# Projections of q and k in five fp32r passes of exact high and low parts, instead of two fp32 matmuls

## Chip, cores, metric

One core of a Trainium2 chip. The metric is the time of one execution on the device, in microseconds (us). Engines are named as in the profile: PE is TensorE (PEld its weight loads), DVE is VectorE, ACT is ScalarE, POOL is GpSimd, SP is SyncE, whose queue issues most of the DMAs.

## What is computed

A small language-model tower over B = 16 sequences of T = 256 tokens, D = 192 features: embeddings with a time encoding and a layer norm, one attention layer with relative positions, one feed-forward layer with routed class tokens. The change touches the projections of the attention layer:

```python
h = embed(...)                                    # (16, 256, 192), layer norm inside
x = layernorm(h)
q, k, v = (x @ qkv_w.T + qkv_b) by head           # 12 heads of 16
attn = softmax((q @ k.T + q . rel_emb) * scale)   # rel_pos clipped to +-16
h = h + (attn @ v) @ out_w.T + out_b
h = h + ffn(layernorm(h))
```

## The kernel before

The program has three stages on each engine: an opening (time encoding, gathers of the embedding tables by POOL, weights), the attention stage, and the feed-forward stage. All order is written out by hand; engines meet by semaphores.

The attention stage is a pipeline over sequences. `phase_b` calls `body(b, ...)` for b = -2 to 16, and a body is 12 slots, k = 0 to 11, one per head. In body b the heads of sequence b are transposed and summed (`now`), sequence b+1 gets its scores and part of its projections (`ahead`), and sequence b+2 its normalised rows and their transposes (`ahead2`); sequence b-1 gets its output projection (`before`). Bodies 1 to 4 are written out, bodies 5 to 12 are a hardware loop of four pairs (an odd body, then an even one), bodies 13 to 16 are written out again. `norms` puts the embedding's layer norm of later sequences on DVE: one sequence in each of bodies 1 to 4, and in the loop two sequences per pair, in slots 3, 4, 8, 11 of the odd body and 0, 1, 4 of the even one.

What the change touches, for each sequence u:

- DVE, k = 5: `xn_rows(u)` writes the normalised rows xn (L856), 192 columns for each of two tiles.
- PE, k = 7: four transposes (L1320, L1322) of xn into PSUM bank WB; ACT copies them to `xTs` (L639, L640).
- PE, k = 11 of one body, and k = 2 and k = 3 of the next: `projected` (L1221), each slot two blocks of 128 output rows, each block two fp32 matmuls over the two halves of the 192 features. The profile has an fp32 matmul as two records, so a slot is 8 records ("x8"), and a sequence 24. These three are called groups below.
- DVE and ACT empty the groups into qT (L936, L956) and kT.
- PE, k = 9: `outputs(b, r, 1)` writes bank WB, so it waits until the transposes there have been read (`xT_ready`).
- The groups at k = 11 and k = 3 write bank WB too, and wait for `oT` (L1001), which DVE makes in k = 10 and k = 2.

DVE's scores work (`sums`, L908) runs four heads ahead of PE's transposes and is released by PE's `scores` (L1212) at k = 0, 4 and 8.

SP's queue stores the relative terms of a group of heads and reads them back as windows (`store_terms`, `windows`); for sequence 0 that comes first, then two large loads (w1, w2), then sequence 1.

In the opening DVE waits for ten loads (`attn_in`) before its step 8 of 18, makes `g_sel`, and PE then folds the scale and the head layout into the weights of q (L1193), which ACT copies to `wq`.

Of the kernel before, what the change touches and what calls it, by code (L numbers as in the profile page):

```python
# [40 lines left out]
P = 128  # L41
# [39 lines left out]
KROWS = ONE_LO + 1  # L81

# [37 lines left out]
def tower(nc, io):  # L120
    with ExitStack() as ctx:
# [39 lines left out]
        g_sel = late[:, 2 * D:2 * D + 2 * NH * ROW].rearrange("p (t h r) -> p t h r", t=2, h=NH)  # L161
        at = 2 * D + 2 * NH * ROW
        wq_n = late[:, at:at + 2 * (D + 1)].rearrange("p (t d) -> p t d", t=2)
# [30 lines left out]
        right = late_part(2, 2, LAST)  # L194
        sq = late_part(2, NB + 2 * NCLS)
# [11 lines left out]
        with ExitStack() as during_b:  # L207
# [6 lines left out]
            wq = sb_b("wq", [P, 2, NH * ROW])  # L214
            wk = sb_b("wk", [P, 2, NH * ROW])
# [17 lines left out]
            oT = sb_b("oT", [P, 2, GRP, T])  # L233
# [15 lines left out]
            "g_ready", "wq_psum", "wq_ready", "relbd_ready", "blocks_in",  # L249
# [19 lines left out]
        TV0, WQ0 = 0, 0  # L269
        S0, T0, UB, WB = 0, HG, HG + 2, HG + 3  # L270
# [103 lines left out]
        def _(sp):  # L374
# [19 lines left out]
            for dst, name in ((g_sel[:, :, :, :], "g_sel"),  # L394
                              (g_blk[:, :, :], "g_blk"), (rel_hd[:, :, :], "rel_hd"),
                              (wq_n[:, :, :], "wq_n"), (wk[:, :, :], "wk"), (wv[:, :, :], "wv"),
# [67 lines left out]
        def _(pool):  # L464
# [8 lines left out]
            chain(pool.memset(wq[LAST:P, 1, :], 0.0))  # L473
# [65 lines left out]
        def _(act):  # L539
# [25 lines left out]
            act.wait_ge(s["zeroed"], 2)  # L565
            act.wait_ge(s["wq_psum"], 1)
            act.activation(wq[:, 0, :], psum[:, WQ0, 0:NH * ROW], ACT.Copy)
            act.activation(wq[0:LAST + 1, 1, :], psum[0:LAST + 1, WQ0 + 1, 0:NH * ROW], ACT.Copy)\
                .then_inc(s["wq_ready"], 1)

            def slot(b, r, k, now, before, ahead, ahead2):
# [64 lines left out]
                if ahead2 and k == 7:  # L636
                    u = b + 2
                    act.wait_ge(s["xT_psum"], u + 1)
                    act.activation(xTs[:, r, 0, :], psum[:, WB, 0:T], ACT.Copy)  # L639
                    act.activation(xTs[0:LAST, r, 1, :], psum[0:LAST, WB, T:2 * T], ACT.Copy)\  # L640
                        .then_inc(s["xT_ready"], 1)

# [12 lines left out]
            def x_high(b):  # L655
                act.wait_ge(s["x_cuts"], b + 1)
# [78 lines left out]
        def _(dve):  # L735
# [145 lines left out]
            last.then_inc(s["relbd_ready"], 1)  # L881
            for b in range(8, 13):
                step(b)

            dve.wait_ge(s["norm_in"], 32)
            for b in range(13, B + 2):
                step(b)
                if b in (13, 14, 15, 16):
                    embedded(0, 1, 2 * (b - 13))
                    embedded(0, 1, 2 * (b - 13) + 1)  # L890

            def xn_rows(b):

                wait(dve, s["xT_psum"], b)
                normalise([xn[:, c, 0:D] for c in range(TC)], b).then_inc(s["xn_ready"], 1)
# [24 lines left out]
            def slot(b, r, k, now, before, ahead, ahead2):  # L920
# [37 lines left out]
                if ahead2 and k == 5:  # L958
                    xn_rows(b + 2)
                if before and k == 7:  # L960
# [15 lines left out]
                if isinstance(b, int) and b == B - 3 and k in (3, 6, 10):  # L976
                    t = (3, 6, 10).index(k)
                    if t == 0:
                        dve.wait_ge(s["ffn_in"], 64)
                        dve.wait_ge(s["blocks_in"], 32)  # L980
                        dve.tensor_copy(x_lo[LAST:P, 1, :], xT[LAST:P, 1, :])
# [43 lines left out]
            def x_parts(b):  # L1025
# [3 lines left out]
                dve.wait_ge(s["x_cuts"], b + 1)  # L1029
# [139 lines left out]
        def _(pe):  # L1169
# [21 lines left out]
            for bank, lo, hi in ((WQ0, 0, P), (WQ0 + 1, P, D + 1)):  # L1191
                for t in range(2):
                    last = mm(psum[0:hi - lo, bank, 0:NH * ROW], wq_n[:, t, lo:hi],  # L1193
# [3 lines left out]
            pe.wait_ge(s["wq_ready"], 1)  # L1197
# [20 lines left out]
            def projected(bank, column, w, at, ru):  # L1218

                for t in range(2):  # L1220
                    last = mm(psum[:, bank, column * T:(column + 1) * T],  # L1221
                              w[:, t, at * P:(at + 1) * P], xTs[:, ru, t, :],
                              start=t == 0, stop=t == 1)
# [11 lines left out]
            def slot(b, r, k, now, before, ahead, ahead2):  # L1235
# [25 lines left out]
                if ahead and k == 2:  # L1261
# [3 lines left out]
                    projected(UB, 0, wq, 2, 1 - r)  # L1265
                    projected(UB, 1, wk, 0, 1 - r).then_inc(s["qk_psum"], 1)
                if ahead and k == 3:
# [4 lines left out]
                    projected(WB, 0, wk, 1, 1 - r)  # L1272
                    projected(WB, 1, wk, 2, 1 - r).then_inc(s["qk_psum"], 1)
# [6 lines left out]
                if now and k in (5, 9):  # L1280
# [7 lines left out]
                    elif ahead2:  # L1288
                        pe.wait_ge(s["xT_ready"], b + 3)
# [331 lines left out]
```

## Time and profile before

| | |
|---|---|
| median of 3 runs | 631.37 us (630.69 to 634.24) |
| the profiled execution | 632.04 us, span 630.0 us |
| mean granted TensorE clock | 0.971 |
| busy in the span | PE 88%, DVE 70%, ACT 65%, POOL 36% |
| attention stage, bodies -2 to 15 | about 52 to 472 us |
| one pair of bodies of the loop | 47.2 us |

A sum is made against the profiled execution: its 630.0 us of span, and 2.04 us around it that no row shows. The change in a run's median is taken to be the same number of us.

### The profile page before, as it was taken

To read this page: it belongs to the slowest core of one execution; us is meant where nothing else is said; L and a number is where in the kernel's file an instruction comes from. 1 tells how busy PE (TensorE), PEld (TensorE's weight loads), DVE (VectorE), ACT (ScalarE), POOL (GpSimd) and SP (SyncE) were. 2 spreads that over 40 slices of the span, in tenths; PEclk is the share of its full clock that TensorE was granted. 3 is DMA by queue.
4 is the path that set the end of the run, shared out by engine and by line. 5 is a ranking of instruction groups with operands and counts; after the bars stand their busy time and mean duration, and the time that the engine had idled before them with its cause. 6 is when DMAs were issued, how large, how long until landed. Compare 5 with 4: busy or idle time off the path is not lost.

```text
span 630.0 us, 15269 instructions
## 1 busy us (share of the span) xinstructions
PE 553.1 (88%) x4482; PEld 452.6 (72%) x4482; DVE 440.7 (70%) x1775; ACT 408.6 (65%) x1301; POOL 223.7 (36%) x156
## 2 busy tenths in 40 slices
PE   2355588799999899999999999999877989999996
PEld 1013366677777677787787787778667779999995
DVE  6693787898798888688788788788945553444423
ACT  3662278588888588888888888888953252333320
POOL 8567757777667767677000000050000000000001
PEclk9996799899999899999999999999988998999999
DMA  1734676666656556666322222222165000000001
GB/s 31 170 40 66 102 181 109 103 109 104 103 103 109 84 104 104 101 108 105 69 60 55 61 60 55 58 64 60 34 251 193 14 20 18 24 24 24 24 25 30
DMA packets 89396, 49.77 MB, mean 79 GB/s; under 512 B 60108, under 2 KB 88428, under 8 KB 88952
## 3 DMA queue, kind: packets, MB, share of 16 engines
q1 hardware_dynamic: 70648, 36.42, 21.5%
q0 software_dynamic: 18688, 12.67, 15.9%
q8 instruction: 23, 0.38, 0.3%
q14 instruction: 37, 0.30, 0.2%
HBM read 33.39 MB, written 15.58 MB: 78 GB/s over the span
## 4 chain that ended last, share of the span: by engine, by line
PE 64%; DVE 20%; issue 5%; DMA 5%; SPq 4%; ACT 2%; DVEq 0%
PE psum L1221 11%; PE psum L1407 10%; PE psum L1242 9%; PE psum L1390 8%; PE psum L1212 7%; PE psum L1360 5%; DVE prob L908 4%; PE psum L1304 3%; PE psum L1229 3%; DMA rel_terms<-r_sb 2%; PE psum L1340 2%; PE psum L1365 2%; SPq L426 2%; DVE bn L819 1%; DVE shared L764 1%
## 5 line engine op out<-in xcount | busy, mean ns | idle before, releaser
L583 ACT ACTIVATE prob<-prob,smin 128x256 f32<-128x256 f32 x384 | 190.2, 501 | 0.1
L908 DVE CUSTOM_DVE_ANT_0 prob<-psum,near 128x256 f32<-128x256 f32 x384 | 142.7, 419 | 36.3 <-PE psum L1212 31.4
L1242 PE MATMUL psum<-ident,prob 128*128 128x128 f32 x768 | 116.7, 276 | 6.6 <-DVE late L930 5.0
L1242 PEld LDWEIGHTS psum<-ident,prob 128*128 128x128 f32 x768 | 91.9, 142 | 19.6 <-issue 6.6
L596 ACT ACTIVATE late<-psum 128x512 f32<-128x512 f32 x128 | 74.9, 586 | 12.7 <-PE psum L1242 12.0
L583 ACT ACTIVATION_READ_ACCUMULATOR prob<-prob,smin 128x1 f32 x384 | 74.3, 194 | 0.0
L719 ACT ACTIVATE late<-psum 128x512 f32<-128x512 f32 x48 | 28.2, 598 | 64.9 <-PE psum L1390 64.8
L1407 PE MATMUL psum<-shared,late 128*128 128x192 f32 x384 | 67.0, 332 | 0.0
L1407 PEld LDWEIGHTS psum<-shared,late 128*128 128x128 f32 x384 | 63.7, 194 | 0.7 <-issue 0.7
L500 POOL DMA_INDIRECT h<-in_npi,idx x32 | 49.6, 1551 | 32.4 <-DMA h<-in_word,idx 31.5
L1390 PE MATMUL psum<-x_hi,w_hi 128*128 128x256 f32 x192 | 54.8, 302 | 5.5 <-DVE x_lo L1031 4.5
L500 POOL DMA_INDIRECT h<-both_rows,idx x32 | 49.7, 1555 | 23.4 <-DMA h<-in_posi,idx 20.4
L1212 PE MATMUL psum<-kT,qT 32*128 32x256 f32 x768 | 56.0, 406 | 1.2 <-DVE smin L908 1.1
L500 POOL DMA_INDIRECT h<-in_word,idx x32 | 49.8, 1556 | 15.8 <-DVE h L771 6.7
L500 POOL DMA_INDIRECT h<-in_posi,idx x32 | 49.5, 1548 | 15.1 <-DMA h<-in_npi,idx 12.4
L1221 PE MATMUL psum<-xTs,wq 128*128 128x256 f32 x192 | 50.2, 400 | 4.5 <-DVE oT L1001 2.9
L1390 PE MATMUL psum<-x_lo,w_hi 128*128 128x256 f32 x192 | 52.5, 291 | 0.0
L1360 PE MATMUL psum<-late,v 128*32 128x256 f32 x768 | 51.4, 385 | 0.0
L1221 PE MATMUL psum<-xTs,wk 128*128 128x256 f32 x192 | 48.4, 391 | 2.7 <-DVE oT L1001 2.7
L647 ACT ACTIVATE o_sb<-psum 128x256 f32<-128x256 f32 x48 | 18.4, 383 | 43.6 <-PE psum L1365 43.6
L930 DVE COPY late<-psum 128x512 f32<-128x512 f32 x64 | 44.0, 687 | 3.3 <-PE psum L1242 3.1
L1212 PEld LDWEIGHTS psum<-kT,qT 32*128 32x128 f32 x768 | 35.5, 188 | 10.9 <-issue 8.8
(174 smaller groups left out, 997.4 us busy)
## 6 DMA issues: line engine op xcount, KB each, us to landing
rel_terms<-r_sb SPq DMA_DIRECT2D x48, 252.0 KB, 2.2
near<-rel_terms SPq DMA_DIRECT2D x384, 24.0 KB
near<-in_win SPq DMA_DIRECT2D x1, 3840.0 KB, 13.0
wout<-in_wout SPq DMA_DIRECT2D x1, 2880.0 KB, 10.8
out_y<-h SPq DMA_DIRECT2D x16, 96.0 KB
out_y<-h SPq DMA_DIRECT2D x16, 91.5 KB
shared<-in_w SPq DMA_DIRECT2D x1, 1152.0 KB, 6.5
shared<-in_w SPq DMA_DIRECT2D x1, 576.0 KB, 8.4
```

The lines of the kernel that those rows point to most:

```text
L500: pool.indirect_dma_start(out=h[:, tile, :], out_offset=None, in_=tables[j], in_offset=bass.IndirectOffsetOnAxis(ap=idx[:, j, tile:tile + ...
L583: ins = act.activation(prob[:, m, c, :], prob[:, m, c, :], ACT.Exp, bias=smin[:, m, c:c + 1], scale=-1.0, accum_out=rsum[:, g, c, hg:hg + 1])
L596: act.activation(pT[:, k // HG, k % HG, :, :] .rearrange("p s t -> p (s t)"), psum[:, T0 + k % 2, :], ACT.Copy).then_inc(s["pT_act"], 1)
L719: act.activation(gT[:, r, 2 * j:2 * j + 2, :].rearrange("p n t -> p (n t)"), psum[:, 3 * r + j, :], ACT.Gelu).then_inc(s["f_ready"], 1)
L908: last = dve.tensor_tensor_reduce(prob[:, m, c, :], psum[:, S0 + hg, c * T:(c + 1) * T], rel[:, g, c, hg, REL_AT[c]:REL_AT[c] + T], 1.0, B ...
L930: dve.tensor_copy(pT[:, k // HG, k % HG, :, :] .rearrange("p s t -> p (s t)"), psum[:, T0 + k % 2, :])\
L1212: last = mm(psum[:, S0 + hg, c * T:(c + 1) * T], qT[at:at + ROW, ru, g, c * P:(c + 1) * P], kT[at:at + ROW, ru, g, :], start=True, stop=Tr ...
L1221: last = mm(psum[:, bank, column * T:(column + 1) * T], w[:, t, at * P:(at + 1) * P], xTs[:, ru, t, :], start=t == 0, stop=t == 1)
L1242: last = nc.tensor.transpose(psum[:, T0 + k % 2, t * T + c * P:t * T + (c + 1) * P], prob[:, k % RING, c, t * P:(t + 1) * P], ident[:, :])
L1360: mm(psum[k * ROW:(k + 1) * ROW, WB, 0:T], v1[:, r, t, HG * g + k, :], pT[:, g, k, t, :], start=t == 0, stop=t == 1, tile_position=(0, k * ...
L1390: last = mm(psum[:, 3 * r + j, k * T:(k + 1) * T], w, x, start=m == 0, stop=m == len(passes) - 1)
L1407: last = mm(psum[:, 7, c * D:(c + 1) * D], gT[:, r, n, c * P:(c + 1) * P], w2[:, n, :], start=n == 0, stop=n == HT - 1)
```

## The change

The weights of q and k and the transposed rows x are split exactly into a high part (12 low bits of the word masked off) and a low part (the difference), both fp32r. A block of a projection is then five fp32r matmuls instead of two fp32 ones: high by high, high by low, low by high for the first 128 features, and two that hold the last 64 features, the high and low parts stacked on the 128 partitions. The feed-forward stage does this already (`first`, L1390, and DVE's L1027, L1030, L1031, ACT's L657).

The core of the diff:

```diff
             def projected(bank, column, at):
+                n = slice(at * P, (at + 1) * P)
+                passes = ((w_hi[:, 0, n], x_hi[:, 0, :]), (w_hi[:, 0, n], x_lo[:, 0, :]),
+                          (w_lo[:, n], x_hi[:, 0, :]), (w_hi[:, 1, n], x_hi[:, 1, :]),
+                          (w_hi[0:KROWS, 2, n], x_lo[0:KROWS, 1, :]))
+                for m, (w, x) in enumerate(passes):
+                    last = mm(psum[:, bank, column * T:(column + 1) * T], w, x,
+                              start=m == 0, stop=m == len(passes) - 1)
-                for t in range(2):
-                    last = mm(psum[:, bank, column * T:(column + 1) * T],
-                              w[:, t, at * P:(at + 1) * P], xTs[:, ru, t, :], ...)
...
+            # ACT, opening (before: two copies of 384 columns to wq)
+            act.wait_ge(s["qk_cuts"], 1)
+            act.activation(w_hi[:, :, K_COLS], k_cut, ACT.Copy).then_inc(s["qk_highs"], 1)
             act.wait_ge(s["wq_psum"], 1)
+            act.activation(q_raw, psum[:, WQ0:WQ0 + 3, 0:HALF], ACT.Copy)\
+                .then_inc(s["wq_copied"], 1)
+            act.wait_ge(s["qk_cuts"], 2)
+            act.activation(w_hi[:, :, Q_COLS], q_cut, ACT.Copy).then_inc(s["qk_highs"], 1)
...
+            # DVE, opening
+            weights_cut(k_cut, k_raw)                 # ahead of step 8
             for b in range(8, 13):
                 step(b)
...
+            weights_low(K_COLS, k_cut, k_raw, 1)      # behind the last step
+            dve.wait_ge(s["wq_copied"], 1)
+            weights_cut(q_cut, q_raw)
+            dve.wait_ge(s["blocks_in"], 32)
+            dve.tensor_copy(x_lo[LAST:P, 1, :], xT[LAST:P, 1, :])
+            weights_low(Q_COLS, q_cut, q_raw, 2)
...
             def xn_rows(b):
+                normalise([xn[:, c, 0:D] for c in range(TC)], b)
+                normalise([xn[:, c, D:2 * P] for c in range(TC)], b, slice(P, D))\
+                    .then_inc(s["xn_ready"], 1)
...
+                # DVE
+                if ahead2 and k == 8:
+                    dve.wait_ge(s["xT_ready"], u + 1)
+                    dve.tensor_scalar(x_cut[...].bitcast(I32), psum[:, WB, :].bitcast(I32), MASK,
+                                      None, ALU.bitwise_and).then_inc(s["x_cuts"], 1)
+                if ahead2 and k == 9:
+                    dve.tensor_tensor(x_lo[:, 0, :], xTs[:, r, 0, :], x_cut[:, 0, :], ...)
+                    dve.tensor_tensor(x_lo[0:LAST, 1, :], xTs[0:LAST, r, 1, :], ...)\
+                        .then_inc(s["x_lows"], 1)
...
+                # ACT
+                if ahead2 and k == 9:
+                    act.wait_ge(s["x_cuts"], u + 1)
+                    act.activation(x_hi[:, :, :], x_cut[:, :, :], ACT.Copy)\
+                        .then_inc(s["x_highs"], 1)
...
                     elif ahead2:                      # PE, k == 9
-                        pe.wait_ge(s["xT_ready"], b + 3)
+                        pe.wait_ge(s["x_cuts"], b + 3)
...
                 if ahead2 and k == 11:                # PE
-                    pe.wait_ge(s["xT_ready"], u + 1)
+                    pe.wait_ge(s["x_highs"], u + 1)
+                    pe.wait_ge(s["x_lows"], u + 1)
...
-            for bank, lo, hi in ((WQ0, 0, P), (WQ0 + 1, P, D + 1)):
+            for x in range(3):                        # PE, opening: 3 banks instead of 2
```

The raw weights of k are loaded as 128x1152 instead of 128x768 (576 KB for 384 KB), those of q as 128x768 instead of 128x386 (384 KB for 193 KB). The transposes of k = 7 have 128 columns of xn each, where two of four had 64. oT moves from its own memory to the shared area, the copy of L981 moves from body 13 to the opening, and POOL no longer clears part of wq.

Where the order changes, first on DVE, from the end of the opening's steps to the first emptied projection. Before:

```order
L771 TENSOR_TENSOR h<-shared 128x384
L856 TENSOR_SCALAR xn<-h,mean,rstd 128x192 x2
L936 TENSOR_TENSOR qT<-psum,q_mask 128x512
L956 TENSOR_TENSOR qT<-psum,q_mask 128x256
L819 BN_STATS bn<-h 128x6 x2
```

And after the change, at the same place ("late" is the area that holds the raw weights, "shared" here is x_cut):

```order
L786 TENSOR_TENSOR h<-shared 128x384
L904 TENSOR_TENSOR w_lo<-late 128x384
L907 TENSOR_TENSOR w_hi<-late 64x384
L907 TENSOR_TENSOR w_hi<-late 1x384
L899 TENSOR_SCALAR late<-late 128x1152
L925 CAST x_lo<-xTs 64x256
...
L871 TENSOR_SCALAR xn<-h,mean,rstd 128x192 x2
L871 TENSOR_SCALAR xn<-h,mean,rstd 128x64 x2
L1003 TENSOR_SCALAR shared<-psum 128x512
L1011 TENSOR_TENSOR x_lo<-xTs,shared 128x256
L1013 TENSOR_TENSOR x_lo<-xTs,shared 64x256
L974 TENSOR_TENSOR qT<-psum,q_mask 128x512
```

Eight instructions (the "..." stands for a second L904 and two L907) have come between the last step and xn, and five more between xn and qT.

Second, DVE in slots 8 and 9 of body 2, which is written out. Before:

```order
L964 TENSOR_TENSOR h<-psum,h 128x384
L930 COPY late<-psum 128x512
L908 ISA prob,smin<-psum,near 128x256
L908 ISA smin 128x1
...
L930 COPY late<-psum 128x512
L908 ISA prob,smin<-psum,near 128x256
```

After:

```order
L1020 TENSOR_TENSOR h<-psum,h 128x384
L968 COPY late<-psum 128x512
L1003 TENSOR_SCALAR shared<-psum 128x512
L946 ISA prob,smin<-psum,near 128x256
L946 ISA smin 128x1
...
L968 COPY late<-psum 128x512
L1011 TENSOR_TENSOR x_lo<-xTs,shared 128x256
L1013 TENSOR_TENSOR x_lo<-xTs,shared 64x256
L946 ISA prob,smin<-psum,near 128x256
```

The cut stands ahead of the next head's scores work, and the two subtractions ahead of the one after; behind both stands oT of k = 10 (L1001, now L1054).

Third, PE, the group of k = 11 in body -1, with its neighbours. Before:

```order
L1229 MATMUL psum<-rel_bd,qT 128x128 x2
L1340 MATMUL psum<-wv,xTs 128x192 x4
L1221 MATMUL psum<-xTs,wq 128x256 x4
L1242 MATMUL psum<-ident,prob 128x128 x4
L1212 MATMUL psum<-kT,qT 128x256 x8
```

After, the same group:

```order
L1396 MATMUL psum<-wv,xTs 128x192 x4
L1278 MATMUL psum<-x_hi,w_hi 128x256
L1278 MATMUL psum<-x_lo,w_hi 128x256
L1278 MATMUL psum<-x_hi,w_lo 128x256
L1278 MATMUL psum<-x_hi,w_hi 128x256
L1278 MATMUL psum<-x_lo,w_hi 128x256
...
L1298 MATMUL psum<-ident,prob 128x128 x4
L1265 MATMUL psum<-kT,qT 128x256 x8
```

Four fp32 instructions (8 records) have become ten fp32r ones, of which the second five are left out here; the group's place among its neighbours is the same.

## Rows read from the trace of the kernel before

**Rows 1.** Page, part 4: the chain that ended last, by engine.
```profile
PE 64%; DVE 20%; issue 5%; DMA 5%; SPq 4%; ACT 2%; DVEq 0%
```

**Rows 2.** A loop pair: us; busy of PE, PEld, DVE, ACT, POOL; PEclk; DMA.
```profile
289.08:336.26 47.18, 46.94 (x421) 37.57 (x421) 38.02 (x165) 40.52 (x146) 8.19 (x6) 1.00 0.34 72
```

**Rows 3.** Timeline of PE, start and length: around 304 and around 560 us.
```profile
304.27 1.89 PE L1221 MATMUL psum<-xTs,wq 128*128 128x256 f32 x8
306.00 0.60 PE L1242 MATMUL psum<-ident,prob 128*128 128x128 f32 x4
...
560.39 0.28 PE L1390 MATMUL psum<-x_lo,w_hi 128*128 128x256 f32 x1
560.50 0.28 PE L1390 MATMUL psum<-x_hi,w_lo 128*128 128x256 f32 x1
```

**Rows 4.** DVE by line and shape: xcount | busy us, mean ns | idle before.
```profile
L930 DVE COPY late<-psum 128x512 f32<-128x512 f32 x64 | 44.0, 687 | 3.3 <-PE psum L1242 3.1
L771 DVE TENSOR_TENSOR h<-shared 128x384 f32<-128x384 f32 x16 | 8.8, 552 | 0.1
L1027 DVE TENSOR_SCALAR shared<-xTs 128x512 int32<-128x512 int32 x16 | 6.8, 427 | 31.4 <-ACT xTs L651 31.4
L1030 DVE TENSOR_TENSOR x_lo<-xTs,shared 128x256 fp32r<-128x256 f32 x16 | 6.8, 426 | 0.6
L856 DVE TENSOR_SCALAR xn<-h,mean,rstd 128x64 f32 x20 | 5.3, 311 | 0.0
L983 DVE TENSOR_SCALAR shared<-shared 128x768 int32<-128x768 int32 x3 | 1.7, 556 | 0.0
```

**Rows 5.** ACT by line and shape, the same columns.
```profile
L558 ACT ACTIVATE shared<-shared 128x764 f32<-128x764 f32 x16 | 14.0, 875 | 11.8 <-DVE shared L764 11.8
```

**Rows 6.** Page, parts 2 and 6: GB/s in 40 slices of 15.75 us; a large load.
```profile
GB/s 31 170 40 66 102 181 109 103 109 104 103 103 109 84 104 104 101 108 105 69 60 55 61 60 55 58 64 60 34 251 193 14 20 18 24 24 24 24 25 30
near<-in_win SPq DMA_DIRECT2D x1, 3840.0 KB, 13.0
```

**Rows 7.** The chain in order of time (start, us), opening and first bodies.
```profile
24.25 5.66 DMA q_mask<-in_q_mask
84.95 8.82 DMA rel_terms<-r_sb
104.48 4.05 DMA near<-rel_terms
```

**Rows 8.** Timeline of PE where the clock is low or PE waits for oT.
```profile
54.76 3.67 PE L1221 MATMUL psum<-xTs,wq 128*128 128x256 f32 x8 [0.73 <-ACT xTs L640]
115.75 3.36 PE L1221 MATMUL psum<-xTs,wk 128*128 128x256 f32 x8 [1.73 <-DVE oT L1001]
207.67 3.07 PE L1221 MATMUL psum<-xTs,wq 128*128 128x256 f32 x8 [1.82 <-DVE oT L1001]
336.26 1.99 PE L1221 MATMUL psum<-xTs,wk 128*128 128x256 f32 x8 [0.24 <-DVE oT L1001]
```

**Rows 9.** Timeline of DVE, body 2, k = 4 to k = 10: first and last row.
```profile
145.11 0.42 DVE L908 CUSTOM_DVE_ANT_0 prob<-psum,near 128x256 f32<-128x256 f32 x1 [2.27 <-PE psum L1212]
156.46 0.42 DVE L1001 TENSOR_TENSOR oT<-o_sb,psum 128x256 f32<-128x256 f32 x1
```

**Rows 10.** Timeline of DVE across a pair of the loop: where it waits.
```profile
316.15 0.42 DVE L908 CUSTOM_DVE_ANT_0 prob<-psum,near 128x256 f32<-128x256 f32 x1 [0.63 <-PE psum L1212]
322.23 0.69 DVE L930 COPY late<-psum 128x512 f32<-128x512 f32 x1 [0.20 <-PE psum L1242]
323.37 0.42 DVE L908 CUSTOM_DVE_ANT_0 prob<-psum,near 128x256 f32<-128x256 f32 x1 [0.45 <-PE psum L1212]
323.72 0.42 DVE L908 CUSTOM_DVE_ANT_0 prob<-psum,near 128x256 f32<-128x256 f32 x1
335.79 0.42 DVE L1001 TENSOR_TENSOR oT<-o_sb,psum 128x256 f32<-128x256 f32 x1
339.99 0.42 DVE L908 CUSTOM_DVE_ANT_0 prob<-psum,near 128x256 f32<-128x256 f32 x1 [1.86 <-PE psum L1212]
```

More of the change, by code:

```diff
@@ L81 @@
 KROWS = ONE_LO + 1
+HALF = NH * ROW
 class Chain:
@@ L160, in tower @@
         modal, seg = (late[0:BOTH, x * D:(x + 1) * D] for x in (0, 1))
[L161 to L163 removed]
+        at = 2 * D
+        g_sel = late[:, at:at + 2 * HALF].rearrange("p (t h r) -> p t h r", t=2, h=NH)
+        q_cut = late[:, at:at + 3 * HALF].rearrange("p (t n) -> p t n", t=3)
+        at += 2 * HALF
+        wq_n = late[:, at:at + 2 * 3 * P].rearrange("p (t d) -> p t d", t=2)
+        at += 2 * 3 * P
+        q_raw, k_raw, k_cut = (late[:, at + x * 3 * HALF:at + (x + 1) * 3 * HALF]
+                               .rearrange("p (t n) -> p t n", t=3) for x in range(3))
         pT = late[:, :].rearrange("p (g h s t) -> p g h s t", g=GRP, h=HG, s=2)
@@ L269, in tower @@
         TV0, WQ0 = 0, 0
+        Q_COLS, K_COLS = slice(0, HALF), slice(HALF, 2 * HALF)
         S0, T0, UB, WB = 0, HG, HG + 2, HG + 3
@@ L881, in _, with weights_cut, weights_low @@
             last.then_inc(s["relbd_ready"], 1)
+            def weights_cut(cut, raw):
+                dve.tensor_scalar(cut.bitcast(I32), raw.bitcast(I32), MASK, None,
+                                  ALU.bitwise_and).then_inc(s["qk_cuts"], 1)
+            def weights_low(columns, cut, raw, n):
+                dve.wait_ge(s["qk_cuts"], n)
+                dve.tensor_tensor(w_lo[:, columns], raw[:, 0, :], cut[:, 0, :], ALU.subtract)
+                dve.wait_ge(s["qk_highs"], n)
+                for t, lo, hi in ((1, LAST, P), (2, ONE_LO, KROWS)):
+                    last = dve.tensor_tensor(w_hi[lo:hi, t, columns], raw[lo:hi, t, :],
+                                             cut[lo:hi, t, :], ALU.subtract)
+                last.then_inc(s["qk_split"], 1)
+            weights_cut(k_cut, k_raw)
             for b in range(8, 13):
@@ L1216, in scores, with projected @@
                 last.then_inc(s["s_psum"], 1)
-            def projected(bank, column, w, at, ru):
-                for t in range(2):
-                    last = mm(psum[:, bank, column * T:(column + 1) * T],
-                              w[:, t, at * P:(at + 1) * P], xTs[:, ru, t, :],
-                              start=t == 0, stop=t == 1)
+            def projected(bank, column, at):
+                n = slice(at * P, (at + 1) * P)
[5 more added lines that the diff above has]
+                              start=m == 0, stop=m == len(passes) - 1)
                 return last
```

84 lines of the change are left out of this document (48 added, 36 removed).

## The prediction

> **What bounds the kernel now.** I read the chain that ended last first: PE holds 64% of it and DVE 20% [rows 1]. So PE is the bound in most places, but not in all, and the question for each stretch is which of the two ends last. The table by stage says how close they are: in one pair of the loop (47.18 us) PE is busy 46.94, DVE 38.02 and ACT 40.52 at full clock [rows 2]. DVE has 9.2 us free per pair. The timelines then say where these lie. In body 2 DVE waits 2.27 us for the scores of k = 4 and from there runs without a gap to oT of k = 10 at 156.46, which PE's group of k = 11 waits for [rows 9]. In the loop it is the odd body: DVE waits for the scores of k = 4 until 316.15, then idles only 0.20 and 0.45 until oT at 335.79, which the next body's group of k = 3 waits for (0.24 us of PE idle); the free time is in the even body, for instance 1.86 us at 339.99 [rows 8, 10]. So in those stretches DVE is just in time, and work put on it there comes out in the time. In the opening and up to about 109 us PE is no bound at all: the chain goes through DVE, loads and SP's queue [rows 7].
>
> **What PE saves.** A warm group is 8 records from 304.27 to 306.00, 1.73 us; an fp32r matmul of the same 256 columns starts 0.11 to 0.12 us after the one before (560.39 to 560.50) [rows 3], and ten of them take 1.19. Saved: 0.54 per group, 1.62 per sequence, 48 groups. At the lower clock a group takes 3.67, 3.36 or (partly) 3.07 [rows 8]; ten fp32r at half the rate are 2.3 (estimate, twice 1.19), so 1.4, 1.0 and 0.8 are saved there. The wider transposes cost nothing that I count: two weight loads per sequence go from 64 to 128 columns, beside running matmuls.
>
> **What DVE gets per sequence.** The cut reads 512 columns from PSUM: as L930, 0.69. The two subtractions: as L1030, 0.43 each. Two pieces of xn of 64 columns: 0.31 each, 0.27 by busy time [rows 4]. Together 2.15; but an instruction right behind another starts 0.07 before that one's recorded end (323.37 to 323.72 is 0.35 for 0.42) [rows 10], so five more add 1.8. That is my value; 2.15 is the upper end. The Trainium skill (VectorE: DVE Perf Modes, "Mode 2×_2P — use both read ports for one tensor") says that a one-source operation in fp32 gets double rate only from SBUF, since PSUM has one read port. The trace agrees: 0.69 from PSUM, 0.43 from SBUF for 512 columns [rows 4]. By it a cut of xTs would have cost 0.26 less in each body; this one pays the higher price.
>
> ACT gets x_hi (512 columns, under the 0.88 of L558's 764 [rows 5]), at most 1.8 per pair, against 6.7 free [rows 2]: nothing on the path. If it were late, PE's group of k = 11 would be.
>
> **The opening**, all on the path, in order:
> - Loads: 383 KB (392,000 bytes) more before `attn_in` is complete, for which DVE waits until 24.25 + 5.66 [rows 7]. At the 170 GB/s of that slice 2.3 us; at the rate of the largest load (3840 KB in 13.0) 1.3 [rows 6]. I take 2.0.
> - Cut of k's weights ahead of step 8: L1027 and L983 give 0.43 for 512 and 0.56 for 768 columns [rows 4], 0.5 ns per column, so 0.75 for 1152; as DVE is the bound there, +0.7.
> - Behind the last step: three subtractions of 384 columns (as L771, 0.55, 0.47 each in a run): 1.4.
> - Cut of q's weights 0.7, handover, ACT's copy of 1152 columns (1.5 times L558's 0.88: 1.3) [rows 5], handover, two subtractions 0.9: 3.0 with 0.1 for the handovers. DVE's copy and third subtraction lie beside ACT.
> - xn of sequence 0: +0.5. Then x's split stands between the transposes and the first group: cut 0.7, x_lo 0.8 with ACT beside it: 1.5. xn of sequence 1: +0.5.
> - PE: the first group (3.67) -1.4, the second -0.5.
>
> Sum: 2.0 + 0.7 + 1.4 + 3.0 + 0.5 + 1.5 + 0.5 - 1.9 = +7.7. Does anything absorb it? The stores of sequence 0's terms start when its scores do, SP issues the windows, then the two large loads, and the next store lands only after 8.82 us; the windows at 104.48 are late for DVE by the same chain [rows 7]. All of that starts from the first sequence, so it moves as a block: +7.7 still stands at 109 us. The split work of bodies -1 and 0 hides in DVE's waits for these windows. PE's extra third bank of L1193 ends before DVE's steps do.
>
> **Body 1:** DVE sets the way to the group of k = 11; +1.8, and the cold group of 115.75 saves 1.0: +0.8.
>
> **Bodies 2 to 4:** each is a PE stretch with three groups (-1.6) and a DVE stretch as at 145.11 to 156.46, without a gap [rows 9], into which xn, the cut and x_lo all fall (+1.8): +0.2 each, +0.6.
>
> **Loop and after:** the stretch from the group at 207.67 to the scores of body 5, k = 4: -0.8 and two groups -1.1 = -1.9. Then each odd stretch (k = 4 to the next body's k = 3) takes +1.8 less the 0.65 that DVE idles there now: +1.15, four times, +4.6. The groups inside it (k = 11, k = 2) only let PE wait longer. The four groups outside (k = 3, and the even body's k = 11, k = 2 and k = 3) save 2.2 in each of the three stretches between: -6.5. The same four behind the last odd stretch: -2.2. Of body 13 and 14's last three groups (DVE has statistics and the weights' cut there too) I count -0.8, between 0 and -1.6. Sum -6.8.
>
> Does the even body hold? It gets 1.8 on DVE and its groups shorten by 1.6 to 2.2; the free 9.2 of the pair are nearly all there, so about 4 are left. PE's new wait at k = 9 is for the cut, which DVE makes right after its copy of k = 8: free in the loop, and in bodies 2 to 4 it falls inside a time in which PE waits anyway.
>
> **Total:** 7.7 + 0.8 + 0.6 - 6.8 = +2.3 on 632.04, so 634.3 for a profiled run, and 633.7 against the median of 631.37.
>
> **The rivals.** This kernel's runs can tell about 0.5% (3.2 us) from no change.
> 1. *The above*, 630 to 637: chance 0.40.
> 2. *DVE's work is covered* and PE's saving comes out where PE holds the chain. Without the +1.8 of bodies 1 to 4 and the +1.15 of the odd stretches, it is 2.3 - 7.2 - 4.6 = -9.5, and with the two groups inside each odd stretch as well (eight times 0.54) -13.8: 617 to 622. For it: DVE is only 81% busy in a pair [rows 2]. Against: the free time is not in those stretches [rows 9, 10]. It decides if DVE's five instructions cost under 0.65 there. Chance 0.15.
> 3. *The opening is cheaper*: the loads cost nothing, because DVE's wait ends with the slow small loads and not with bytes, and the split runs beside something: 4 to 6 us less in all, 627 to 630. Chance 0.13.
> 4. *PE's clock falls in the new gaps.* PE will idle about 2.5 us around each odd-to-even boundary and 2 us before k = 11 in bodies 2 to 4. After idle stretches before 115.75 and 207.67 the granted clock was at the lower of its two levels (1.2 instead of 2.4 GHz), after 0.24 us at 336.26 it was not [rows 8]; those groups took 3.36 and 3.07 for 1.73, 1.3 to 1.6 us more, and I take 1.6 with what follows at the low clock. Six such places (four boundaries, bodies 2 and 3) give +9.6, three give +4.8: 638 to 643, slower. It decides from idle stretches as long as the 1.7 to 1.8 us there. The Trainium skill (TensorE: Matmul & The Clock Gate, "HAM oscillation — how this bites in real kernels") has it that idle gaps between bursts throttle the engine again; the two cold groups agree. Here the new gaps are cut into pieces by the transposes between them, so I give it 0.17.
> 5. *DVE or ACT late in the even body too* (the k = 9 waits, copies to pT behind the cut, 2.15 instead of 1.8): up to +1 in each of eight bodies beyond the odd stretches, 637 to 641: chance 0.15.
>
> That the fp32r passes don't run at the rate of L1390 I can exclude by its rows: same shapes, same passes.
>
> **Numbers.** Predicted 633.7. Rival 2 and what lies over 642 are left out of the range as far as allowed: 623 to 641. Faster by over 0.5% (under 628.2): rival 2 and half of 3: 0.22. Within: the larger part of the main case and the rest of 3: 0.33. Slower (over 634.5): the rest of the main case, 4 and 5: 0.45.
>
> **What would show it.** The new PE group at 1.2 us warm; the first emptied projection (qT) about 8 us later with DVE's wait for loads near 7.6 instead of 5.6; a loop pair of about 46.2 us for 47.2; PE idle in the loop rising from 0.2 to about 3 us a pair, released by DVE; bodies 2 to 4 as long as before. I am wrong if pairs take 44 us (rival 2), if the clock dips in the loop (4), or if the opening moves by under 5 us.

## The result and the profile after

The changed kernel takes 635.62 us (median of 19 runs, 632.66 to 637.5), the kernel before 629.32 us beside it (19 runs, 625.98 to 634.24). The ratio is 1.0102, interval 1.008 to 1.0124: about 6.3 us slower, where +2.3 was predicted. The profiled execution took 633.86 us with a span of 632.1, only 2.1 more than before's 630.0. Before's profiled execution lies in the upper half of its 19 runs: in its feed-forward stage, from 464.33 us to the end, PE is busy 151.0 us, in that of after, from 469.47 us, 148.0; at 520 to 540 us the granted clock is 0.91 there and 1.00 in after. So I compare the two traces up to the last groups of the attention stage (k = 2 of body 14), where after is 6.1 us behind (434.15 for 428.03), and not their spans.

The chain that ended last in the profile after, by engine (before: [rows 1]):

```profile
PE 53%; DVE 29%; issue 8%; DMA 4%; SPq 3%; ACT 2%; DVEq 1%
```

PE has given 11 points of the chain away, and DVE has taken 9. The table by stage of after has one loop pair as its row (us; busy of PE, PEld, DVE, ACT, POOL; granted clock; DMA), which answers to [rows 2]:

```profile
299.21:345.28 46.07, 44.47 (x432) 35.97 (x432) 41.00 (x175) 41.34 (x148) 0.00 (x0) 1.00 0.25 61
```

46.07 for 47.18; PE was idle for 0.24 us of a pair and is now for 1.60; DVE has 3.0 us more. The timeline of PE after at a warm group (one at the higher of the clock's two levels, 2.4 GHz; cold is the lower, 1.2), three of its ten matmuls (before: [rows 3]), and the groups that wait or are cold (before: [rows 8]):

```profile
342.67 0.36 PE L1278 MATMUL psum<-x_hi,w_hi 128*128 128x256 f32 x1
342.87 0.28 PE L1278 MATMUL psum<-x_lo,w_hi 128*128 128x256 f32 x1
342.99 0.28 PE L1278 MATMUL psum<-x_hi,w_lo 128*128 128x256 f32 x1
```

```profile
63.94 0.55 PE L1278 MATMUL psum<-x_hi,w_hi 128*128 128x256 f32 x1 [2.36 <-DVE x_lo L1013]
...
125.13 0.58 PE L1278 MATMUL psum<-x_hi,w_hi 128*128 128x256 f32 x1 [1.73 <-DVE shared L1054]
...
220.00 0.55 PE L1278 MATMUL psum<-x_hi,w_hi 128*128 128x256 f32 x1 [2.48 <-DVE shared L1054]
```

A matmul every 0.12 us, as said. The first projection of q starts at 63.94 for 54.76, +9.2. The timeline of DVE after, in the opening (the wait for loads answers to the first of [rows 7]):

```profile
30.82 0.16 DVE L884 TENSOR_TENSOR span<-rel_hd 128x2 f32<-128x2 f32 x1 [6.20 <-DMA q_mask<-in_q_mask]
...
32.40 0.74 DVE L899 TENSOR_SCALAR late<-late 128x1152 int32<-128x1152 int32 x1
...
40.67 0.95 DVE L779 SCALAR_TENSOR_TENSOR shared<-shared,psum 128x768 f32<-128x768 f32 x1 [0.52 <-ACT shared L560]
...
54.22 0.55 DVE L904 TENSOR_TENSOR w_lo<-late 128x384 fp32r<-128x384 f32 x1
54.78 1.12 DVE L907 TENSOR_TENSOR w_hi<-late 64x384 fp32r<-64x384 f32 x2
55.94 0.83 DVE L899 TENSOR_SCALAR late<-late 128x1152 int32<-128x1152 int32 x1
56.80 0.29 DVE L925 CAST x_lo<-xTs 64x256 fp32r<-64x256 f32 x1
57.11 0.56 DVE L904 TENSOR_TENSOR w_lo<-late 128x384 fp32r<-128x384 f32 x1
58.00 1.12 DVE L907 TENSOR_TENSOR w_hi<-late 64x384 fp32r<-64x384 f32 x2 [0.33 <-ACT w_hi L577]
59.16 1.19 DVE L871 TENSOR_SCALAR xn<-h,mean,rstd 128x192 f32<-128x192 f32 x4
62.30 0.69 DVE L1003 TENSOR_SCALAR shared<-psum 128x512 int32<-128x512 int32 x1 [1.95 <-ACT xTs L648]
63.02 0.44 DVE L1011 TENSOR_TENSOR x_lo<-xTs,shared 128x256 fp32r<-128x256 f32 x1
63.38 0.41 DVE L1013 TENSOR_TENSOR x_lo<-xTs,shared 64x256 fp32r<-64x256 f32 x1
```

From 53.7 to 60.4 DVE runs almost without a gap through splitting and xn, and PE has nothing to do. The table by stage before and after shows where the two kernels part: from the first group to the group of k = 3 in body 1, from there to k = 11 of body 1, and bodies 2 to 4 (k = 11 to k = 11). Before:

```profile
54.76:115.75 60.99, 43.84 (x315) 33.01 (x315) 42.26 (x199) 32.02 (x110) 41.44 (x27) 0.92 0.64 122
115.75:133.06 17.31, 17.04 (x141) 13.43 (x141) 15.14 (x74) 12.92 (x46) 12.93 (x9) 0.90 0.62 105
133.06:207.67 74.61, 71.02 (x630) 56.37 (x631) 62.97 (x281) 64.31 (x229) 53.61 (x36) 1.00 0.61 104
```

After:

```profile
63.94:125.13 61.19, 42.79 (x330) 35.00 (x330) 45.57 (x209) 32.76 (x112) 41.41 (x28) 0.81 0.63 121
125.13:144.35 19.22, 17.50 (x142) 14.00 (x143) 16.86 (x78) 14.25 (x51) 14.57 (x10) 0.85 0.60 98
144.35:220.00 75.65, 67.19 (x648) 53.92 (x649) 67.36 (x296) 65.06 (x229) 56.21 (x37) 1.00 0.62 104
```

In the first row PE should have saved about 1.9 us, 1.4 net of the longer xn of sequence 1, and the stretch has become no shorter; its clock is 0.81 for 0.92. Body 1 is 1.9 longer at a clock of 0.85 for 0.90. Bodies 2 to 4 are 1.0 longer in all, with 3.8 us less of PE and 4.4 more of DVE.

### The profile page after: what moved, and what is told of

It is laid out like the page before. It is cut to its first block, busy times and chain, and to the rows that moved or that the text cites. A ratio compares the mean times of both kernels' runs of the same rounds, so it can differ in the third digit from the quotient of the medians.

```text
span 632.1 us, 15615 instructions
## 1 busy us (share of the span) xinstructions
PE 533.3 (84%) x4582; PEld 443.0 (70%) x4582; DVE 471.1 (75%) x1863; ACT 418.4 (66%) x1318; POOL 224.3 (35%) x155
## 4 chain that ended last, share of the span: by engine, by line
PE 53%; DVE 29%; issue 8%; DMA 4%; SPq 3%; ACT 2%; DVEq 1%
PE psum L1466 10%; PE psum L1449 7%; PE psum L1298 7%; PE psum L1278 7%; DVE prob L946 6%; PE psum L1265 6%; PE psum L1419 4%; PE psum L1360 3%; PE psum L1285 3%; DMA rel_terms<-r_sb 2%; DVE bn L834 2%; DVE xn L871 2%; PE psum L1396 1%; PE psum L1424 1%; DVE shared L779 1%
## 5 line engine op out<-in xcount | busy, mean ns | idle before, releaser
L1298 PEld LDWEIGHTS psum<-ident,prob 128*128 128x128 f32 x768 | 90.2, 142 | 16.4 <-issue 8.6
L1278 PE MATMUL psum<-x_hi,w_hi 128*128 128x256 f32 x192 | 59.5, 319 | 14.2 <-DVE shared L1054 10.9
L1466 PE MATMUL psum<-shared,late 128*128 128x192 f32 x384 | 65.3, 327 | 0.0
L1466 PEld LDWEIGHTS psum<-shared,late 128*128 128x128 f32 x384 | 62.0, 190 | 0.7 <-issue 0.7
L1449 PE MATMUL psum<-x_hi,w_hi 128*128 128x256 f32 x192 | 53.8, 297 | 5.5 <-DVE x_lo L1084 4.5
L1278 PE MATMUL psum<-x_lo,w_hi 128*128 128x256 f32 x192 | 55.0, 296 | 0.0
L1278 PEld LDWEIGHTS psum<-x_hi,w_hi 128*128 128x128 f32 x192 | 39.3, 205 | 18.2 <-issue 12.4
L1449 PE MATMUL psum<-x_lo,w_hi 128*128 128x256 f32 x192 | 51.8, 287 | 0.0
```

What stands on the lines that cost most here:

```text
L1278: last = mm(psum[:, bank, column * T:(column + 1) * T], w, x, start=m == 0, stop=m == len(passes) - 1)
L1298: last = nc.tensor.transpose(psum[:, T0 + k % 2, t * T + c * P:t * T + (c + 1) * P], prob[:, k % RING, c, t * P:(t + 1) * P], ident[:, :])
L1449: last = mm(psum[:, 3 * r + j, k * T:(k + 1) * T], w, x, start=m == 0, stop=m == len(passes) - 1)
L1466: last = mm(psum[:, 7, c * D:(c + 1) * D], gT[:, r, n, c * P:(c + 1) * P], w2[:, n, :], start=n == 0, stop=n == HT - 1)
```

## The experiments

My theory: DVE's serial work in the opening, and its five instructions per sequence wherever DVE sets the end, cost more than PE saves. The rivals: DVE's work is covered and only the opening costs; or PE's low clock makes the difference. All ratios below are to the kernel before; the changed kernel's is 1.0102, and "against the changed kernel" is the difference of the two ratios times 629.3 us.

### x split, projections as before

The kernel before with this, its projections still reading `xTs` in fp32:

```diff
+                normalise([xn[:, c, D:2 * P] for c in range(TC)], b, slice(P, D))
...
+                if ahead2 and k == 8:     # x_cut from PSUM
+                if ahead2 and k == 9:     # x_lo, two subtractions; ScalarE: x_hi
```

> The kernel before with the splitting of x alone in the bodies: VectorE's two extra pieces of xn, x_cut from PSUM and the two x_lo, ScalarE's x_hi, and TensorE's waits for them; the projections still read the whole x in plain fp32, and the weights are not split. My theory (VectorE's five instructions cost their own length wherever VectorE sets the end: opening about +2.5 us, body 1 +1.9, bodies 2 to 4 +0.8, the odd body of each loop pair +1.15 by four and one more at the end): about +11 us over before, range +8 to +14, so about 640 us; odd bodies longer, even bodies as before. The rival that VectorE's work is covered and the changed kernel lost only by its opening: +3 us or less.

Measured: 643.59 us, ratio 1.0222 (1.018 to 1.0264), +13 to +14 us. Bodies 2 to 4 and the loop pair, in the table by stage:

```profile
134.71:213.93 79.22, 71.23 (x631) 56.40 (x631) 67.73 (x297) 65.32 (x229) 58.10 (x38) 1.00 0.61 102
297.00:345.10 48.10, 47.36 (x421) 37.61 (x421) 40.99 (x175) 41.43 (x147) 0.00 (x0) 1.00 0.23 57
```

Bodies 2 to 4 take 4.6 us more than before's 74.61, 1.5 a body, and DVE is busy 4.8 more: all of its work comes out in the time. The pair takes 0.9 more than 47.18, with 3.0 more of DVE: there two thirds are covered. So "only the opening costs" falls, and the theory holds in its total (8 to 14 were expected) but not in its shares: 0.8 was expected for bodies 2 to 4, and 1.9 for body 1, which took 17.40 us at a clock of 1.00 here for 17.31 at 0.90 before. The trace, of the fastest of the six runs, is 10.7 us behind before at the last groups (438.71 for 428.03).

### Five passes, x not split

The changed kernel; it leaves out the low part of x (`x_lo` is zero) and with it the low parts of the weights of the last 64 features. The second transpose of each pair has 64 columns again:

```diff
-                normalise([xn[:, c, D:2 * P] for c in range(TC)], b, slice(P, D))
...
-                dve.tensor_scalar(x_cut..., psum[:, WB, :]..., MASK, ...)      # k == 8
-                dve.tensor_tensor(x_lo[:, 0, :], ...)                          # k == 9, two
-                    act.activation(x_hi[:, :, :], x_cut[:, :, :], ACT.Copy)
+                    act.activation(x_hi[:, :, :], xTs[:, r, :, :], ACT.Copy)
```

> The changed kernel without VectorE's splitting of x in the bodies: ScalarE writes x_hi straight from xTs, x_lo is zero (so the low parts of x and the low parts of the weights' second half are left out of the result), the five passes stay. My theory: all of TensorE's saving and none of VectorE's cost, about -10 to -11 us against the changed kernel (opening -2.5, bodies 1 to 4 -2.7, loop and end -5 to -6), about 625 us, and faster than before by about 4. The rival that VectorE's work is covered: -3 us or less against the changed kernel, about 633.

Measured: 622.0 us, ratio 0.9878 (0.9838 to 0.9919): 7.7 us faster than before and 14 faster than the changed kernel. Body 1, bodies 2 to 4 and the pair in the table by stage:

```profile
123.93:139.54 15.61, 14.80 (x143) 11.97 (x143) 14.81 (x73) 12.81 (x46) 11.79 (x9) 1.00 0.63 106
139.54:210.77 71.23, 66.92 (x648) 53.89 (x649) 62.91 (x281) 65.32 (x233) 52.83 (x35) 1.00 0.61 106
288.56:333.59 45.03, 44.35 (x432) 35.96 (x432) 37.85 (x165) 41.19 (x148) 6.35 (x5) 1.00 0.33 72
```

These rows price both sides of the trade apart. Bodies 2 to 4: PE's saving is 74.61 - 71.23 = 3.4, 1.1 a body, and DVE's split takes back 75.65 - 71.23 = 4.4, 1.5 a body. A pair: PE saves 47.18 - 45.03 = 2.15, and DVE takes back 46.07 - 45.03 = 1.04. Body 1 is 3.6 us shorter than in the changed kernel, but that isn't the split's length alone: the clock is 1.00 here.

### Weights not split

The changed kernel; it leaves out the low parts of the weights (`w_lo` is zero, `w_hi` is the raw weights in fp32r). The rows of `w_hi` that held low parts now hold the whole weights and bias, so that the last 64 features and the bias count twice: the run is good for its time alone. ACT writes the weights of q once instead of twice, and PE no longer waits for the split:

```diff
-            weights_cut(k_cut, k_raw)
-            weights_low(K_COLS, k_cut, k_raw, 1)
-            weights_cut(q_cut, q_raw)
-            weights_low(Q_COLS, q_cut, q_raw, 2)
```

> The changed kernel without VectorE's eight instructions that split the weights in the opening: ScalarE writes w_hi from the raw weights, w_lo is zero (the low parts of the weights are left out of the result). My theory (serial work on VectorE ahead of the first xn): first projection 4.5 to 5.5 us earlier, and all of it kept to the end, about -5 us against the changed kernel, about 630.5. The rival that the opening's loss is in loads and windows that wait for something else: -1.5 us or less.

Measured: 630.96 us, ratio 1.0023 (0.9995 to 1.005), 5.0 us less than the changed kernel. The first projection starts at 58.4 instead of 63.9 (5.6 less), and at the last group of k = 11 it is 6.9 (421.72 for 428.62). The weights' split, DVE's eight instructions with ACT's copy and the handovers between them, is serial, and nothing behind it absorbs it.

### Idle matmuls to keep the clock up

```diff
+            for x in range(34):     # ahead of the first transposes of x; 8 more ahead of the group
+                mm(psum[:, T0, 0:P], ident[:, :], ident[:, :], start=True, stop=True)
```

> The changed kernel with idle matmuls on TensorE (34 of ident by ident into an unused bank ahead of the first transposes of x, 8 more ahead of the first projection), so that the granted clock is at its high level when the projections of sequence 0 begin. If the clock makes the difference between the +9.1 us predicted at the first projection of q and what is there at body 1: the ten passes take 1.4 instead of 2.46 us, the next twenty 2.6 instead of 4.31, the terms 0.7 instead of 1.22, v 1.6 instead of 2.9, in all -3 to -4 us, about 632. If VectorE and the windows set the end there whatever TensorE does: -1 us or less, about 635.

Measured: 636.41 us, ratio 1.01 (1.0068 to 1.0133), no change. But the 34 ran into the transposes' time: the first group came at 65.9 (+2.0) and yet the last group of k = 11 came 0.8 earlier (427.8). So it was done again with fewer:

> The changed kernel with fewer idle matmuls on TensorE than in the last attempt (23 and 8; there 34 ended 2.8 us after xn was ready and put the first projection 2.0 us later, of which 2.8 us were got back by body 1). If the clock of the opening's projections is worth what that run showed: first projection at 63.9 as in the changed kernel, -2 to -2.8 us at body 1 and to the end, about 633. If the gain there came from the delay itself (something else set the end): no change.

Measured: 634.27 us, ratio 1.0058 (1.0026 to 1.009), 2.8 us less than the changed kernel. The stretch from the first group to body 1:

```profile
64.55:123.31 58.76, 40.98 (x331) 32.95 (x331) 45.95 (x209) 32.87 (x112) 38.59 (x26) 0.85 0.63 120
```

58.76 for 61.19 us, from a first group that starts 0.6 later (64.55 for 63.94). The ten matmuls of the first group take 1.42 instead of 2.46, the next twenty 2.65 instead of 4.31; 2.7 are left at the last group of k = 11 (425.92 for 428.62). The Trainium skill (TensorE: Matmul & The Clock Gate, "HAM oscillation — how this bites in real kernels") has it that idle gaps between bursts throttle the engine; the trace agrees for this place, and the gain says that PE, cold, does set the way between the opening and the windows.

Does before pay the same? The kernel before with 10 and 3 idle matmuls:

> The kernel before with idle matmuls on TensorE (10 and 3) between its opening matmuls and the first projection, whose eight passes took 3.67 us there. If the low clock of the opening costs both kernels alike: -1.5 to -2.5 us against before, about 627.5. If it costs only the changed kernel, because its gap is longer: within 0.5 us of before, about 629.5.

Measured: 628.41 us, ratio 0.9966 (0.9941 to 0.9991), -2.1 us. The clock of the opening costs both kernels. The same stretch:

```profile
55.17:115.12 59.95, 42.34 (x314) 32.07 (x314) 42.29 (x199) 32.02 (x110) 40.79 (x27) 0.94 0.63 121
```

How much of the difference between the kernels it makes isn't settled. By the medians it is 0.7 us (2.8 less 2.1), but the intervals together leave about 3 us open. By the traces it is more: at the group of k = 3 in body 1 the changed kernel has won 1.8 (123.31 for 125.13) and before 0.6 (115.12 for 115.75), at the last group of k = 11 the one 2.7 and the other 1.0 (420.95 for 421.95). So the clock of the opening makes some 0.7 to 1.7 of the 6.3 us, where the upper figure rests on single executions.

### The second copy of x by TensorE

Instead of DVE's two extra pieces of xn:

```diff
-                        last = nc.tensor.transpose(psum[:, WB, ...], xn[:, c, P:2 * P], ident[:, :])
+                        for lo in (0, LAST):
+                            last = mm(psum[lo:lo + LAST, WB, ...], xn[:, c, P:D], ident[:, :],
+                                      start=True, stop=True, tile_position=(0, lo))
```

> The changed kernel without VectorE's two extra 64-column pieces of xn in the bodies: TensorE writes the second copy of the 64 channels itself, by one more narrow matmul against the identity per 128 tokens into the upper 64 partitions. If VectorE's own length is what counts (taking all of the splitting of x away, about 2.5 us of VectorE a body, brought 13.6 us): a fifth of that, -2.7 us against the changed kernel, down to -4 with the opening's 1.0 us counted in full; loop pairs about 45.8 for 46.07 us; about 632.5. If TensorE's extra work counts as much: no change.

Measured: 641.53 us, ratio 1.0175 (1.0141 to 1.0209), 4.6 us more. This missed on both theories. PE's timeline has why; in the changed kernel:

```profile
307.30 0.27 PE L1376 MATMUL psum<-ident,xn 128*128 128x128 f32 x1
307.41 0.27 PE L1378 MATMUL psum<-ident,xn 128*128 128x128 f32 x1
307.52 0.27 PE L1376 MATMUL psum<-ident,xn 128*128 128x128 f32 x1
307.63 0.27 PE L1378 MATMUL psum<-ident,xn 128*128 128x128 f32 x1
307.74 0.60 PE L1298 MATMUL psum<-ident,prob 128*128 128x128 f32 x4
```

and here:

```profile
310.10 0.27 PE L1374 MATMUL psum<-ident,xn 128*128 128x128 f32 x1
310.31 0.44 PE L1377 MATMUL psum<-ident,xn 128*64 128x128 f32 x4
310.68 0.33 PE L1374 MATMUL psum<-ident,xn 128*128 128x128 f32 x1
310.94 0.44 PE L1377 MATMUL psum<-ident,xn 128*64 128x128 f32 x4
311.31 0.66 PE L1296 MATMUL psum<-ident,prob 128*128 128x128 f32 x4
```

From the first transpose to the next heads' is 0.44 us in the one and 1.21 in the other. An fp32 matmul against the identity is two records each, a transpose is one, and between the two kinds there is a gap. The work was moved into the stretch that PE sets (k = 3 to k = 11), and what DVE was relieved of counts in the other, from k = 11 to the next k = 3: the pair takes 47.20 us for 46.07. The stretches that end at k = 11 take 1.4 more (15.40 for 14.58 from k = 3 of the even body, 17.01 for 16.45 from k = 2 of the odd one), and that from the odd body's k = 11 to the next k = 2 only 0.25 less (6.63 for 6.88).

### Small loads ahead

```diff
+            # g_blk, rel_hd, rel32, hmask, g_sel: first, on a semaphore of their own ("few_in")
-            dve.wait_ge(s["attn_in"], 16 * N_ATTN)
+            dve.wait_ge(s["few_in"], 16 * N_FEW)
```

> The changed kernel with the four small tables that VectorE needs first (block sums, relative terms, head mask) loaded ahead of the weights and on a semaphore of their own, and the cut of wk moved behind five more time steps. VectorE's wait of 6.20 us that ends at 30.82 falls to about 1 to 2 us: the first projection 4 to 5 us earlier and kept to the end, about 631.5. If windows, gathers or TensorE's opening matmuls are late next: less than 1.5 us of it is left at body 1.

Measured: 636.29 us, ratio 1.0088 (1.0055 to 1.0121), within 1 us of the changed kernel. The timeline of DVE shows the wait move:

```profile
27.48 0.16 DVE L887 TENSOR_TENSOR span<-rel_hd 128x2 f32<-128x2 f32 x1 [2.87 <-DMA late<-in_g_sel]
...
42.62 0.62 DVE L837 BATCH_NORM_STATS2 bn<-h 128x6 f32<-128x192 f32 x2 [4.54 <-POOLq L496]
```

3.3 us won at the loads are lost again, for the rows of the first sequences that POOL gathers: that wait had been hidden behind the one for the loads. The first group starts at 64.53, no earlier than in the changed kernel.

> The changed kernel with all three: the second copy by TensorE, the small loads ahead, the idle matmuls (20 and 8). If the parts add: -2.7, -4.5 and -2.5, in all about -9.5 us against the changed kernel, about 626, and faster than before by 3 to 4 us. If they share one gain, because the same window loads or gathers wait for something else: -5 us, about 630.5.

Measured: 637.54 us, ratio 1.0146 (1.0106 to 1.0186): 2.8 us more than the changed kernel. The three parts by themselves sum to +0.9 (+4.6, -0.9, -2.8); the loss by the second copy outweighs the rest, and 1.9 us of difference is within what three such intervals leave open.

The gap at 42.6 can be filled with work that stands behind it:

```diff
+                if b == 13:
+                    weights_low(K_COLS, k_cut, k_raw, 1)
-                if b in (13, 14, 15, 16):       # layer norm of the first sequence
+                if b in (14, 15, 16, 17):
```

> The changed kernel with the small loads ahead (which alone brought nothing, since VectorE then stood 4.54 us for the gathered rows of sequences 0 and 1), and now with the low parts of wk and two time steps in that gap, and with 16 and 8 idle matmuls on TensorE. If VectorE's own work sets the opening once the gap is filled: first projection 2.5 to 4 us earlier than in the changed kernel (63.9 to about 60.5), and with the clock's 2.3, -5 to -6 us, about 630. If the rows gathered for sequence 1 or the windows of body 1 are late next: no more than the idle matmuls alone brought, -2 us, about 634.

Measured: 631.6 us, ratio 1.0019 (0.9995 to 1.0043), 5.2 us less than the changed kernel, 2.4 less than with the idle matmuls alone. Its trace has the first group at 61.91, 0.9 us after the end of x_lo (0.15 in the changed kernel), since the eight idle matmuls before it ran at the low clock; so the gap would give some 0.7 more with fewer of them (estimate, by this difference). But the last group of k = 11, at 426.1, is level with that of the idle matmuls alone (425.9). The medians and the traces don't agree on whether the filled gap is worth anything behind body 1; that stays open. One thing this trace does show. Its body 1 has all five of DVE's instructions, as in the changed kernel, but ran at full clock:

```profile
122.72:140.44 17.72, 15.19 (x142) 12.06 (x143) 16.91 (x78) 14.13 (x51) 13.57 (x9) 1.00 0.62 102
```

17.72 for 19.22 us at 0.85, and for 18.9 in three other kernels with this body 1, whose group of k = 3 is cold too: 1.2 to 1.5 us there are the clock.

### x_hi by ScalarE from PSUM

```diff
                     act.activation(xTs[0:LAST, r, 1, :], ...)                  # k == 7
+                    act.activation(x_hi[...], psum[:, WB, :], ACT.Copy)
...
-                    dve.tensor_scalar(x_cut..., psum[:, WB, :]..., MASK, ...)
-                    dve.tensor_tensor(x_lo[:, 0, :], xTs[:, r, 0, :], x_cut[:, 0, :], ...)
+                    dve.tensor_tensor(x_lo[:, 0, :], xTs[:, r, 0, :], x_hi[:, 0, :].bitcast(F32), ...)
```

The two subtractions move from k = 9 to k = 8, and PE's wait at k = 9 is for x_hi instead of the cut.

> The changed kernel without x_cut in the bodies: ScalarE writes x_hi as fp32r straight from PSUM right behind xTs, and VectorE takes x_lo against what ScalarE wrote (if ScalarE keeps all bits there, x_lo is zero and the low part of x is left out). VectorE loses its 0.69 us instruction of the 2.5 us of splitting; all of it was worth 13.6 us, so by length -3.7 us, and a little more because x_hi no longer waits for VectorE: -3.5 to -5 us against the changed kernel, about 631.5; the loop pair about 45.8 for 46.07 us. If the price was in the latency of the two subtractions and the extra pieces of xn and not in VectorE's length: -1.5 us or less.

Measured: 630.72 us, ratio 1.0004 (0.9979 to 1.0028), 6.2 us less than the changed kernel and level with before. Body 1, bodies 2 to 4, a pair:

```profile
126.50:143.30 16.80, 15.11 (x143) 12.04 (x143) 15.98 (x78) 14.10 (x50) 11.92 (x9) 1.00 0.59 101
143.30:217.40 74.10, 67.00 (x648) 53.87 (x648) 66.04 (x293) 64.68 (x230) 54.81 (x36) 1.00 0.61 104
295.50:341.00 45.50, 44.24 (x432) 35.94 (x432) 39.84 (x173) 41.29 (x148) 1.55 (x1) 1.00 0.27 64
```

One instruction of 0.69 us less brings 0.5 in each of bodies 2 to 4, and two of them less bring 0.57 in a pair, about the length of one less 0.07 of overlap. Body 1 is 2.4 shorter, at full clock; 0.9 of that is the instruction, by the body 1 at full clock above (16.80 for 17.72), and the rest the clock. By that share the run beats the 3.5 to 5 us that were expected. Whether ScalarE's fp32r copy drops the low bits, so that x_lo holds them, the times can't say: if it keeps them, this kernel is one without the low part of x, at the price of computing it.

### The parts that brought something, together

> The changed kernel with the parts that brought something: x_hi written by ScalarE from PSUM and x_lo taken against it (no x_cut in the bodies), the small loads ahead with the gap filled, and idle matmuls up to the first transposes (25 and 6). If the parts add, x_hi's -5 and the -4 to -2.5 of the filled gap with the clock make about -8 us against the changed kernel, about 627, and 2 to 3.5 us faster than before; first projection at about 61, loop pair 45.5 us. If they share one gain (the stretches of bodies 1 to 4 take up whatever comes earlier): -5 us, about 630.5, no faster than before.

Measured: 623.93 us, ratio 0.9929 (0.9905 to 0.9952): 4.5 us faster than before and 10.9 faster than the changed kernel. The first group starts at 60.17, and the group at k = 2 of body 14 at 422.9, for 434.1 in the changed kernel and 428.0 before. The caution on x_lo holds here too. And before itself has 2.1 us from idle matmuls, so that 2.4 us are left, hardly more than the two intervals leave open.

## Why the prediction held in sign, and where its sizes were off

The shift of after against before, at the same groups, beside the sum:

| place | predicted | measured |
|---|---|---|
| first projection of q | +9.1 | +9.2 |
| group of k = 3 in body 1 (115.75 before, 125.13 after) | +7.7 | +9.4 |
| over body 1 | +0.8 | +1.9 |
| over bodies 2 to 4 | +0.6 | +1.0 |
| from there on | -6.8 | -6.2 up to body 14 |
| in all | +2.3 | +6.1 there, 6.3 by the medians |

The +9.1 is the sum of the opening without the groups and sequence 1: 7.7 + 1.9 - 0.5; both groups' savings come after it.

That the predicted 633.7 us lies only 1.9 from the measured 635.62 is luck in part: it stood on a median of 3 runs, 631.37, and that of 19 runs is 629.32. The change itself was missed by 4.0 us by the medians, and by 3.8 in the traces: 1.7 up to body 1, 1.1 in body 1, 0.4 in bodies 2 to 4 and 0.6 behind.

- **Opening, DVE's side: right in its sum**, by errors that cancel. "Loads 2.0" was 0.9 (DVE goes on at 30.82 for 29.94). Against that stand 0.5 us that the sum doesn't have, a wait for ACT among the time steps (at 40.67; before has none there), and three terms that were larger: k's low part 1.7 for 1.4, as its three subtractions did not overlap (0.56 each), q's part 3.2 for 3.0, and x's split 1.6 for 1.5. That these cancel the 1.1 us of the loads is luck. That the weights' split is serial was shown by leaving it out: 5.6 us at the first projection, 5.0 in the time.
- **Opening, PE's side: the step that failed.** "PE: the first group (3.67) -1.4, the second -0.5." The first gave 1.2 (2.46 for 3.67). But of the second and third groups, which took 3.7 us before (from 60.6 to 64.3, at full clock), I said -0.5, and they took 4.31: +0.6, since before's PE had the high clock there and after's had it only for the last matmuls. Before, PE had been idle for 8.0 us ahead of the transposes and then worked 3.67 us on the first group; after, it was idle for 12.8 and worked 2.46. Which of the two kept the clock low isn't shown. From the first group to body 1 it was 0.81 for 0.92, and 61.19 us for 60.99 say that nothing was saved. I had given the later groups the clock of before and not asked which one the new timing would give. With idle matmuls in both kernels the stretch is 58.76 for 59.95 us: 1.2 of the 1.4 us that the sum had for it are there.
- **Body 1**: +1.9 for +0.8. "The cold group of 115.75 saves 1.0" held (2.50 for 3.36, 0.9), but the stretch ran at 0.85 for 0.90. With the same instructions at full clock it took 17.7 for 18.9 to 19.2 us, so the clock costs 1.2 to 1.5 there. Before paid for a low clock too (0.90), so how much of the missing 1.1 is clock stays open.
- **Bodies 2 to 4: right in the net, +0.33 a body for +0.2**, because both terms were too large and cancel. "Five more add 1.8" measured 1.5, which is also what DVE's busy time grew by; the three groups' 1.6 measured 1.1. Why the third group saves nothing was not tested; probably because the one of k = 11 stands behind oT. In the traces of the six kernels whose bodies are those of the changed kernel this stretch takes 75.3 to 76.1 us, and before's 74.2 and 74.6, so +1.0 is uncertain by some 0.4.
- **The loop: right.** The odd stretch's +1.15 measured +1.04, the four groups' -2.2 measured -2.15, and a pair is 46.07 for 46.2. PE's idle time is 1.6 a pair and not 3. The Trainium skill's rule on reads from PSUM (VectorE: DVE Perf Modes, "Mode 2×_2P — use both read ports for one tensor") is borne out by the cut, 0.69 us, and the run without it showed what that instruction is worth.
- **Rivals.** "DVE's work is covered" is out: x split alone costs 13 us. "The opening is cheaper" is out. "PE's clock falls in the new gaps" was wrong for the loop, where I had put it (1.00 in the pairs, and their groups take 1.4 to 1.5 us in all four), and right in kind for the opening and body 1, where I had not. "DVE or ACT late in the even body too" did not happen: a pair is 46.07 for the main case's 46.2.

## What to carry over

When a change takes work from the engine that ends most stretches and gives some to the next one, price both per stretch: here each of bodies 2 to 4 won 1.1 and paid 1.5, while a loop pair won 2.15 and paid 1.04, and the opening only paid. Of a group of small instructions on such an engine, take away the longest first (the cut from PSUM) and give it to an engine with room; that took back all 6 us, about 1.5 of them through the clock, though it is open whether the low part of x outlives it. Price the clock by the gaps that the change leaves, not by those of before. And where an engine waits for a load, look for what arrives just behind it before the load is moved.

## What the runs showed of the hardware

- A 128x128 fp32 transpose of xn follows the last after 0.11 us. A transpose and two 64-column identity matmuls take about 0.6, so that one body's piece of work became 1.21 us for 0.44.
- 31 idle matmuls of 128 columns in PE's empty time brought 2.8 us to the changed kernel, and 13 brought 2.1 to the one before: the first projections then ran at the high one of the clock's two levels (2.4 GHz) instead of 1.2. The first group came 0.6 and 0.4 us later for it; with 42 of them 2.0 us, and the time was that of the changed kernel.
- DVE subtractions of 384 columns take 0.56 us over 128 partitions, over 64 and over a single one (L904, L907).
